# Routing in half-width ranks and shifted prefix sums, codes multiplied in by the scalar engine, b2 added tile by tile

## The edit

Ranks and comparisons are kept in float16. The prefix sums over tiles are made by five shifted additions over all tiles, not by one addition for each tile, and the counting products take all tiles of a bank at once. `rhs` is written by VectorE as zeros and ones and multiplied in place with the token codes by ScalarE, in four parts of eight experts. The gates of the experts are worked out after that, and TensorE waits for `rhs` part by part. The product of gates and b2 is gone; the result tensor that it started is started with zeros, and the evacuation of each tile adds b2, loaded for each expert and spread over the partitions, before the gate is multiplied in.

```diff
-        cmp_g = sb("cmp_g", [P, NT, 1, G, G])
-        rank_g, rank_e = sb("rank_g", [P, NT, 1, G]), sb("rank_e", [P, NT, G, E])
+        cmp_g = sb("cmp_g", [P, NT, 1, G, G], F16)
+        rank_g, rank_e = sb("rank_g", [P, NT, 1, G], F16), sb("rank_e", [P, NT, G, E], F16)
+        ZT = 16
+        scan = [sb(f"scan{i}", [P, ZT + NT, GE], F16) for i in range(3)]
...
+            sp.dma_start(d["y"][1][0:N, :].rearrange("(p t) d -> p t d", t=NT),
+                         zeros[:, 0:D].unsqueeze(1).broadcast_to([P, NT, D])).then_inc(s_yout, 16)
...
+            def code_lists(k):
+                es = slice(PER * k, PER * k + PER)
+                for t in range(NT):
+                    by = nc.scalar.mul(rhs[:, :, es, t], rhs[:, :, es, t], code[:, t:t + 1])
+                by.then_inc(s_rhs, 1)
+            act.wait_ge(s_it, 1)
+            code_lists(0)
             act.wait_ge(s_comb, 1)
             act.wait_ge(s_one, 2)
             nc.scalar.copy(xrow[:, :, GATE0:XROW].rearrange("p t (e g) -> p t e g", g=G), comb[:].rearrange("p t g e -> p t e g")).then_inc(s_row, 1)
+            for k in range(1, CODED):
+                code_lists(k)
...
             for k, (t0, n) in enumerate(LG):
-                for t in range(t0, t0 + n):
-                    o = GE * (t - t0)
-                    nc.tensor.matmul(bank[4 + k][:, o:o + GE], ltri[:, :], mask[:, t].rearrange("p g e -> p (g e)"),
-                                     start=True, stop=False)
-                    nc.tensor.matmul(bank[4 + k][:, o:o + GE], ones[:, :], before[:, t, :], start=False, stop=True)
+                out = bank[4 + k][:, 0:GE * n]
+                nc.tensor.matmul(out, ltri[:, :], scan[0][:, ZT + t0:ZT + t0 + n, :].rearrange("p t e -> p (t e)"), start=True, stop=False)
+                nc.tensor.matmul(out, ones[:, :], upto[:, t0:t0 + n, :].rearrange("p t e -> p (t e)"), start=False, stop=True)
...
             for e in range(GE):
+                if e % PER == 0:
+                    pe.wait_ge(s_rhs, e // PER + 1)
...
-                link(nc.vector.tensor_scalar(rank[:], rank[:], float(k), None, ALU.is_lt))
-                link(nc.vector.tensor_tensor(ex[:], ex[:], rank[:], ALU.mult))
+                link(nc.vector.scalar_tensor_tensor(out=ex[:], in0=rank[:], scalar=float(k), in1=ex[:], op0=ALU.is_lt, op1=ALU.mult))
...
-            for t in range(NT):
-                last = nc.vector.tensor_tensor(before[:, t + 1, :], before[:, t, :],
-                                               mask[:, t].rearrange("p g e -> p (g e)"), ALU.add)
+            for step, back in enumerate((1, 2, 4, 8, 16)):
+                dst = scan[2 - step % 2]
+                last = nc.vector.tensor_tensor(dst[:, ZT:, :], src[:, ZT:, :], src[:, ZT - back:ZT + NT - back, :], ALU.add)
...
-            link(nc.vector.scalar_tensor_tensor(out=place[:], in0=place_i[:], scalar=1.0, in1=mask_f[:],
-                                                op0=ALU.add, op1=ALU.mult))
-            nc.vector.tensor_scalar(place16[:], place[:], -1.0, None, ALU.add).then_inc(s_pl, 1)
             for a in range(SLOTS):
-                last = nc.vector.scalar_tensor_tensor(out=rhs[:, a], in0=tile_of[:], scalar=float(a),
-                                                      in1=code_b[:], op0=ALU.is_equal, op1=ALU.mult)
-            last.then_inc(s_rhs, 1)
+                last = nc.vector.tensor_scalar(rhs[:, a], tile_of[:], float(a), None, ALU.is_equal)
+            last.then_inc(s_it, 1)
+            dve.wait_ge(s_mf, 1)
+            nc.vector.scalar_tensor_tensor(out=place16[:], in0=place_i[:], scalar=1.0, in1=mask_f[:],
+                                           op0=ALU.add, op1=ALU.mult).then_inc(s_pl, 1)
+            dve.wait_ge(s_exp, 2)
+            gates(exp_e, rank_e, sum_e, KE)
...
+            def load_b2(q, e):
+                sp.dma_start(b2[q][:, :], io["b2"][bass.ds(e, 1), :].rearrange("o d -> (o d)").partition_broadcast(P)).then_inc(s_b2[q], 16)
...
-                pe.wait_ge(s_ev, g1)
+                pe.wait_ge(s_of, g1)
...
-            def evacuate(g, r, e):
+            def evacuate(g, r, e, q):
...
-                nc.vector.tensor_scalar(part[:, bass.ds(r * D, D)], ops[:, 0:D], gates[:, bass.ds(r * GE + e, 1)],
-                                        1.0 / WSCALE, ALU.mult, ALU.mult).then_inc(s_ev, 1)
+                nc.vector.scalar_tensor_tensor(out=part[:, bass.ds(r * D, D)], in0=ops[:, 0:D], scalar=1.0 / WSCALE, in1=b2[q][:, :],
+                                               op0=ALU.mult, op1=ALU.add).then_inc(s_of, 1)
+                dve.wait_ge(s_of, g + 2)
+                nc.vector.tensor_scalar(part[:, bass.ds(r * D, D)], part[:, bass.ds(r * D, D)], gates[:, bass.ds(r * GE + e, 1)],
+                                        None, ALU.mult).then_inc(s_ev, 1)
```

More of the change, by code:

```diff
@@ L567, in route @@
         br = sb("br", [P, NR])
-        b2 = sb("b2", [GE, D])
         b1 = sb("b1", [GE, M])
@@ L584, in route @@
         el = sb("el", [P, NT, G, E])
-        cmp_g = sb("cmp_g", [P, NT, 1, G, G])
-        rank_g, rank_e = sb("rank_g", [P, NT, 1, G]), sb("rank_e", [P, NT, G, E])
+        cmp_g = sb("cmp_g", [P, NT, 1, G, G], F16)
+        rank_g, rank_e = sb("rank_g", [P, NT, 1, G], F16), sb("rank_e", [P, NT, G, E], F16)
+        in_g = sb("in_g", [P, NT, G], F16)
         top_g, top_e = sb("top_g", [P, NT, 1]), sb("top_e", [P, NT, G])
@@ L589, in route @@
         sum_g, sum_e = sb("sum_g", [P, NT, 1]), sb("sum_e", [P, NT, G])
-        mask = sb("mask", [P, NT, G, E], F16)
+        ZT = 16
+        scan = [sb(f"scan{i}", [P, ZT + NT, GE], F16) for i in range(3)]
+        mask = scan[0][:, ZT:, :].rearrange("p t (g e) -> p t g e", g=G)
+        upto = scan[2][:, ZT - 1:ZT + NT, :]
         comb = sb("comb", [P, NT, G, E])
-        before = sb("before", [P, NT + 1, GE], F16)
         ltri = sb("ltri", [P, P], F16)
@@ L596, in route @@
         place_i = sb("place_i", [P, GE, NT], I32)
-        place = sb("place", [P, GE, NT])
         place16 = sb("place16", [P, GE, NT], F16)
@@ L600, in route @@
         code = sb("code", [P, NT])
-        code_b = sb("code_b", [P, GE, NT], F16)
-        mask_f = sb("mask_f", [P, GE, NT])
+        mask_f = sb("mask_f", [P, GE, NT], F16)
         iota = sb("iota", [P, P, NT], F16)
         LISTS = 3
+        CODED = 4
+        PER = GE // CODED
         RHS, OH = SLOTS * GE * NT, LISTS * P * NT
@@ L607, in route @@
         one_hot = arena[:, RHS:RHS + OH].rearrange("p (l q t) -> p l q t", l=LISTS, t=NT)
-        cmp_e = arena[:, RHS + OH:RHS + OH + 2 * NT * GE * E].bitcast(F32).rearrange("p (t g j i) -> p t g j i", g=G, j=E, i=E)
+        cmp_e = arena[:, RHS + OH:RHS + OH + NT * GE * E].rearrange("p (t g j i) -> p t g j i", g=G, j=E, i=E)
         codes = sb("codes", [P, NCOL])
@@ L616, in route @@
         earlier = sb("earlier", [GE, 2 * GE + 1 + GE // SETS])
-        combT = sb("combT", [GE, NT, P])
-        hb = xn
         s_in, s_b1in = sem("router_in"), sem("b1_in")
@@ L631, in route @@
         s_oh, s_lf, s_lev = sem("one_hots_ready"), sem("list_full"), sem("list_copied")
-        s_ct, s_ctev, s_b2f, s_b2ev = sem("combT_full"), sem("combT_copied"), sem("b2_full"), sem("b2_added")
         s_one = sem("const_columns_set")
-        s_comb, s_mf = sem("weights_ready"), sem("mask_and_code_spread")
-        s_hb, s_cz = sem("b2_weighed"), sem("cmp_zeroed")
+        s_comb, s_mask, s_mf = sem("weights_ready"), sem("mask_ready"), sem("mask_spread")
+        s_cz, s_sz, s_it = sem("cmp_zeroed"), sem("scan_zeroed"), sem("tile_matches")
         s_h, s_yout = sem("h_final"), sem("y_started")
@@ L644, in _ @@
             for dst, src in ((wr, io["wr"][0:P, :]), (wrr, io["wr"][P:D, :]), (br, io["br"].partition_broadcast(P)),
-                             (b2, io["b2"][:, :]), (ltri, io["ltri"][:, :]), (ones, io["ones"][:, :]),
+                             (ltri, io["ltri"][:, :]), (ones, io["ones"][:, :]),
                              (iota, io["iota"]), (code, io["code"][:, :]), (pad_row, io["pad_row"][:, :]),
@@ L661, in _ @@
             sp.dma_start(d["xrow"][0:N, :].rearrange("(p t) d -> p t d", t=NT), xrow[:, :, :]).then_inc(s_rowout, 16)
-            sp.wait_ge(s_hb, (NT + 1) // 2)
-            sp.dma_start(d["y"][1][0:N, :].rearrange("(p t) d -> p t d", t=NT), hb[:, :, :]).then_inc(s_yout, 16)
             sp.wait_ge(s_zout, 48)
@@ L671, in _ @@
             nc.gpsimd.memset(zeros[:, :], 0.0).then_inc(s_z, 1)
+            for b in scan:
+                nc.gpsimd.memset(b[:, 0:ZT, :], 0.0).then_inc(s_sz, 1)
             nc.gpsimd.memset(xrow[:, :, CONST0 + 1:GATE0], 0.0).then_inc(s_one, 1)
@@ L701, in _ @@
                 copy_columns(g)
-            act.wait_ge(s_in, 160)
-            nc.scalar.copy(code_b[:], code[:, :].unsqueeze(1).broadcast_to([P, GE, NT])).then_inc(s_mf, 1)
             for n, ex in enumerate((exp_g, exp_e)):
@@ L706, in _ @@
                 nc.scalar.activation(ex[:], ex[:], ACT.Exp).then_inc(s_exp, 1)
```

(88 more changed lines are left out.)

## What the kernel has to compute

```python
h = concat(patches @ proj_w.T + proj_b + pos_emb, weight[x_txt])      # 32 x 68 tokens, D = 192
h = h + attention(layernorm(h))                                       # 12 heads of 64
x = layernorm(h)                                                      # 2176 tokens
gw = top2_softmax(x @ Wg + bg)          # over G = 4 groups
ew = top4_softmax(x @ We[g] + be[g])    # over E = 8 experts of each group
combine = gw[:, :, None] * ew           # 8 of 32 weights of a token are not 0
for g in range(4):
    hid = gelu(x @ W1[g] + b1[g])       # 192 -> 768, each expert
    o = hid @ W2[g] + b2[g]             # 768 -> 192
    y += einsum('end,ne->nd', o, combine[:, g, :])
return h + y
```

## Where the time went without the edit

| what | value |
|---|---|
| time, median of 3 runs | 1019.04 us (1016.29 to 1021.97) |
| profiled execution: time, span | 1021.0 us, 1019.2 us |
| busy in the span | TensorE 882.9 us (87%), VectorE 706.6 (69%), ScalarE 626.6 (61%), GpSimd 504.2 (49%) |
| routing, 345 to 371 us: busy | VectorE 23.4 of 26.0 us, TensorE 15.0, ScalarE 7.6 |
| lists, 371 to 415 us: busy | VectorE 43.1 of 44.0 us, TensorE 40.9, ScalarE 1.3 |
| expert loop, 500 to 700 us: busy | TensorE 192.9 of 200.0 us, VectorE 148.1, ScalarE 162.2, GpSimd 162.7 |
| granted clock of TensorE in these three stretches | 0.50, 0.50, 1.00 |

### Profiler output for the unedited kernel

How to read it: one execution, slowest core, us unless ns; L and a number is a source line. 1 busy time by engine, 2 the same in 40 slices (tenths; PEclk the granted TensorE clock), 3 DMA queues, 4 the chain that set the end, 5 groups by cost and what they waited for, 6 DMA issues and landing times.

```text
span 1019.2 us, 36139 instructions
## 1 busy us (share of the span) xinstructions
PE 882.9 (87%) x12455; PEld 826.5 (81%) x12456; DVE 706.6 (69%) x1797; ACT 626.6 (61%) x1408; POOL 504.2 (49%) x370
## 2 busy tenths in 40 slices
PE   3969999999998199599999999999989999999960
PEld 2757887787897078499998999989989899899960
DVE  1457777777775899766767768687677767766661
ACT  0366666666622120377878778787788878877750
POOL 3011111111000000358888788887888878777771
PEclk9969999999997555599999999999999999999995
DMA  9400000000031110595757757586486757744447
GB/s 232 93 1 2 1 0 0 0 0 0 0 101 70 75 79 2 162 241 121 175 122 176 161 92 199 123 216 125 66 198 145 160 122 169 175 68 66 65 67 219
DMA packets 55588, 104.20 MB, mean 102 GB/s; under 512 B 9652, under 2 KB 33791, under 8 KB 55172
## 3 DMA queue, kind: packets, MB, share of 16 engines
q0 software_dynamic: 30912, 37.57, 21.8%
q1 hardware_dynamic: 23428, 65.37, 21.5%
q10 hardware_dynamic: 1216, 0.84, 0.3%
HBM read 80.55 MB, written 23.20 MB: 102 GB/s over the span
## 4 chain that ended last, share of the span: by engine, by line
PE 44%; DMA 4%; ACT 4%; issue 3%; DVE 1%; POOL 1%; DVEq 0%; SPq 0%; ACTq 0%; POOLq 0%
PE hps L1147 22%; PE ops L1156 19%; PE xps L1131 3%; DMA xg<-xrow_d,get_at 2%; ACT xT L1209 1%; ACT hid L1214 1%; ACT hidh L1213 1%; POOL xg L1083 1%; DMA ysum<-yb_d 1%; DMA ya_d<-part,put_at 1%; DMA yb_d<-part,put_at 0%; ACT unit_gelu L1220 0%; DVE part L1280 0%; SPq L1073 0%; DVE ysum L1325 0%
## 5 line engine op out<-in xcount | busy, mean ns | idle before, releaser
L1147 PE MATMUL hps<-xT,w1h 128*128 x1836 | 256.7, 220 | 19.2 <-issue 11.5
L1083 POOL DMA_INDIRECT xg<-xrow_d,get_at x162 | 181.7, 1122 | 165.3 <-DVE get_at L1298 103.8
L1156 PE MATMUL ops<-w2h,hidh 128*128 128x192 f16 x924 | 228.4, 247 | 2.0 <-DVE part L1280 1.9
L1156 PE MATMUL ops<-w2h,hidl 128*128 128x192 f16 x924 | 228.2, 247 | 0.0
L1156 PE MATMUL ops<-w2l,hidh 128*128 128x192 f16 x924 | 228.1, 247 | 0.0
L1272 DVE TENSOR_TENSOR hidl<-hid,hidh 128x384 f16<-128x384 f32 x306 | 170.9, 558 | 77.4 <-ACT hid L1214 71.6
L1147 PE MATMUL hps<-xT,w1lb 66*128 x918 | 204.0, 222 | 0.0
L1147 PE MATMUL hps<-xT,w1hr 128*128 x918 | 201.8, 220 | 0.0
L1147 PE MATMUL hps<-xT,w1l 128*128 x918 | 201.2, 219 | 0.0
L1213 ACT ACTIVATE hidh<-hps 128x384 f16<-128x384 f32 x306 | 152.7, 499 | 77.0 <-PE ops L1156 74.1
L1147 PEld LDWEIGHTS hps<-xT,w1h 128*128 128x128 f16 x1836 | 153.1, 99 | 27.0 <-issue 26.0
(11 more groups left out here) (211 smaller groups left out, 1887.3 us busy)
## 6 DMA issues: line engine op xcount, KB each, us to landing
raw_set<-in_W SPq DMA_DIRECT2D x25, 576.0 KB
raw_set<-in_W SPq DMA_DIRECT2D x25, 384.0 KB, 4.0
raw1r_set<-in_W SPq DMA_DIRECT2D x50, 192.0 KB
raw<-in_W SPq DMA_DIRECT2D x9, 576.0 KB
arena<-in_xpT SPq DMA_DIRECT2D x9, 384.0 KB, 22.6
raw<-in_W SPq DMA_DIRECT2D x9, 384.0 KB
raw1r<-in_W SPq DMA_DIRECT2D x18, 192.0 KB
xg<-xrow_d,get_at POOLq DMA_INDIRECT x162
```

The source lines that it names most:

```text
L1083: pool.indirect_dma_start(xg[:, XROW * r:XROW * r + XROW], None, d["xrow"][:, :], bass.IndirectOffsetOnAxis(ap=get_at[:, r:r + 1], axis=0) ...
L1147: mm = nc.tensor.matmul(o, w, x, start=(k == 0), stop=(k == len(terms) - 1))
L1156: mm = nc.tensor.matmul(ops[:, 0:D], a[i][:, col], w[q][:, wcol], start=(i == 0 and c == 0 and a is hidh and w is w2h), stop=(i == 1 and c ...
```

## A guess before measuring

VectorE's serial chain was taken to bound the routing and TensorE, busy 193 of 200 us, the expert loop. Savings of 13.4 us less 3.6 us of costs gave about 10 us less: 1009 us, between 1002 and 1017 us.

## On the chip

Change in run time: +3.2%.

| kernel | median (us) | lowest to highest | ratio to before, 95% interval |
|---|---|---|---|
| before | 1018.81 | 1016.29 to 1021.97 (4 runs) | |
| changed | 1055.30 | 1044.06 to 1059.89 (4 runs) | 1.032 [1.022, 1.042] |
| changed, measured again | 1046.09 | 1043.38 to 1051.60 (4 runs) | 1.0259 [1.0223, 1.0295] |

The changed kernel is slower by 3.2% and 2.6%, which is 26 to 33 us, where 10 us less was forecast. (The medians themselves lie 36.5 us apart in the first measurement and 27.8 us in the second, whose kernel before took 1018.32 us.) Its times scatter more than those of before. The profiled execution is the longest of its four, and the losses in its trace lie at the upper end; the first ratio is worked out without that run (1059.89 us), which counts as disturbed. The second measurement stands beside an experiment on the same chip.

A forecast was written before the change was run, and what follows sets the result against it.

The forecast's parts named there:

- all that VectorE saves before its first one-hot: Routing stretch: VectorE's serial chain holds up TensorE, ScalarE and experts, so its 13.4 us saving shortens the kernel one for one.
- the ScalarE multiplications: Routing: 68 of 144 strided elements, 0.3 to 0.45 us each, first 17 behind expert gates, rest behind lists; 0.3 us added.
- the second pass at 39 us of VectorE: Expert loop: 154 evacuations each get a second VectorE pass, an estimated 0.25 us with its wait, 39 us in all.
- 3 us of that: Expert loop: TensorE bounds it and VectorE idles; only tiles that also split weights run VectorE full, adding 3 us.
- the strongest rival: Expert loop: second pass delays hidl every tile, all 0.25 us landing on TensorE, 39 us against 13, 1044 us; slower: chance 0.06.
- Eighteen comparisons with a constant on 544 float16 elements: Routing: the 18 indicator passes without the code factor fall from 0.64 us to 0.22 us each, 7.5 us less.

The follow-up runs named there:

- an experiment on the same chip: The changed kernel with each row of b2 stored 128 times in DRAM, so a load reads 128 addresses: 1028.87 us, ratio 1.0117.
- the new routing alone: Changed kernel with the one-pass evacuation of before, no b2 loads, no new SyncE wait, b2 left out: 1016.70 us, ratio 0.9985.
- the second pass alone: Changed kernel with its two-pass evacuation adding zeros for b2, without b2 loads and SyncE's new wait: 1028.58 us, ratio 1.0108.

## Review

### Why the prediction was wrong

The main cause of the slowdown is the way in which b2 is loaded for each expert. Each of 32 loads spreads one row of 768 bytes over 128 partitions and so reads the same row 128 times. With nothing changed but that b2 lay in DRAM 128 times, so that a load read 128 addresses, the changed kernel took 1028.9 us, and unchanged on the same chip 1046.1 us: 17.2 us. Why 128 reads of one row are slower than reads of 128 rows is not shown. The rest is the second VectorE pass, 11.9 us (1028.6 us against 1016.7 us without loads), while the new routing brought 1.3 us in the measured time (1016.7 us against 1018.0 us), which the noise hardly separates from nothing. From 1018.0 us the three give 1045.8 us, the second measurement of the changed kernel; of its first, 1055.3 us, the further 9 us lie within a scatter of 1044 to 1060 us and have no cause shown. The three are prices in this order and not for any order: with the one-pass evacuation of before, the loads and SyncE's wait alone took the kernel from 1016.7 to 1049.2 us.

Point by point:

- The forecast let all that VectorE saves before its first one-hot come off the end one for one: this step failed. The saving itself was right, 13.1 us in the trace for 13.4 us forecast. But the lists then waited 5.1 us for ScalarE, so the final list came only 7.5 us earlier, and with the new routing alone the kernel took 1.3 us less. Of the other 6 us its trace shows 4.5 us in the expert loop, where the usual step between tiles was 3.52 us and not 3.41 us; the cause stays open.
- It took the ScalarE multiplications at 0.3 to 0.45 us each, hidden but for 0.3 us: mis-sized. They took 0.65 us each, 17 of them 11.1 us against some 10.8 us for the 8 lists of a part, and the first 17 ended 4 us after the first one-hot stood ready.
- It took the second pass at 39 us of VectorE: mis-sized by half. It is 0.50 us per tile, 77 us, since the second instruction waits 0.23 us for the first and then takes 0.33 us.
- It let 3 us of that reach the end, in the tiles that also split weights: the place was right, the size was not. The cost was 11.9 us. In the trace it shows around the splits, about 0.3 us for each expert, some 10 us; elsewhere the step between tiles was 3.41 us, as before the change. So the strongest rival, a late `hidl` in every tile for 39 us, did not happen either: with the second pass alone TensorE waited 3.8 us for `hidl` in all. The kernel ended near the rival's 1044 us for another reason.
- The b2 loads had no term at all. This is the step that decided: the forecast counted VectorE's passes and TensorE's waits in the loop and left out 32 new transfers of 96 KB. Each tile waits for its gather and scatter-add, and these now ran beside the new loads. In the changed kernel VectorE waited 45.5 us for gathered rows (31.7 us in a second trace), with b2 stored 128 times 9.8 us, before 4.9 us, and the chain that ended last went from 4% to 26% DMA (13% in the second trace). The Trainium skill, DMA: Bandwidth & Descriptors, "Queues, rings and completion order", says that the engines take turns between queues packet by packet; a gather delayed by loads queued from another engine agrees with this. The turns alone do not tell the two kinds of load apart: SyncE's queue moved 30036 packets and 68.50 MB with either.
- SyncE's new wait before it queues weights was not priced either. Without b2 loads it costs nothing: with the second pass and the wait the kernel took 1024.6 us, without the wait 1028.6 us. Beside the one-row loads it took 1043.7 us with the wait and 1040.0 us without, within the scatter, and this stays open.

### What to carry to other kernels

Where work is moved from one product per kernel to an operand per tile or expert, price its loads as well as its arithmetic, and look first at what else waits for the DMA in that loop. A small row wanted in all partitions is cheaper stored 128 times than read 128 times, where the loop lives on gathers: here 17 us for the same bytes. When a step is handed to a second engine in strided pieces, measure one piece of that very shape first: here it took 0.65 us and not 0.3 to 0.45 us, and no longer hid.

### What the runs showed of the hardware

A load of 128 pieces of 768 bytes landed in 4.8 us (median) when all pieces were one row, and in 2.4 us when they were 128 rows. The Trainium skill, DMA: Bandwidth & Descriptors, "Rules for kernel authors", says that the source of a DMA may repeat, as in a broadcast. The runs agree that it may, and show a price: 17.2 us for 32 such loads in this kernel.

A ScalarE multiplication in place of 144 float16 elements, 18 groups of 8 with 34 bytes from one element to the next, with a per-partition factor took 0.65 us back to back. The Trainium skill, ScalarE: Activation LUTs, "What ACT_TABLE_LOAD costs", gives 186 ns and 0.833 ns per element, 93 ns more for such a factor and 93 ns less by overlap, from which an estimate is 0.31 us. The trace has twice that, and the measurement decides. No run here separates what the stride costs from the rest.

Eighteen comparisons with a constant on 544 float16 elements took 3.88 us, 0.22 us each, where the same comparisons with a second tensor multiplied in had taken 0.64 us each; this was as forecast.
